# Bias fills of a DRAM scratch moved from the attention heads to the projection rounds, and one weight slab issued two heads later

**Trace summary.** One profiled execution on the slowest core, in us unless ns is written; L12 is line 12 of the kernel. 1 busy time (PEld: TensorE's weight loads), 2 busy tenths in 40 slices (PEclk: granted clock), 3 DMA queues, 4 the chain that ended last, 5 costly groups with the idle time before them and its releaser, 6 DMA issues.

```text
span 1735.3 us, 27203 instructions; the slowest of 8 cores (1718.8 to 1735.3 us)
## 1 busy us (share of the span) xinstructions
PE 1680.4 (97%) x9554; PEld 893.4 (51%) x9554; DVE 1141.2 (66%) x1275; ACT 756.8 (44%) x846; POOL 140.5 (8%) x172
## 2 busy tenths in 40 slices
PE   7999999999999989998999999999999999999997
PEld 3444444344433434443444485766758485766743
DVE  0744464347788868768886785756657575756757
ACT  2054454557777868767234322223131322223124
POOL 2010000100000000011032200000000000000000
PEclk9999999999999999999999999999999999999999
DMA  9998777734447352338577545444454545444454
GB/s 131 150 153 155 142 125 132 153 69 101 103 107 180 106 139 84 82 73 189 103 182 205 123 74 97 82 89 89 83 97 74 97 74 98 79 92 86 86 97 195
DMA packets 58442, 198.63 MB, mean 114 GB/s; under 512 B 8724, under 2 KB 8776, under 8 KB 53832
## 3 DMA queue, kind: packets, MB, share of 16 engines
q0 software_dynamic: 32912, 126.92, 43.2%
q1 hardware_dynamic: 25400, 69.98, 12.7%
HBM read 288.55 MB, written 35.23 MB: 187 GB/s over the span
## 4 chain that ended last, share of the span: by engine, by line
PE 79%; DMA 10%; DVE 5%; issue 2%; DVEq 2%; ACT 2%; POOL 0%; SPq 0%; ACTq 0%; POOLq 0%
PE ps L1150 22%; PE ps L1156 20%; PE ps L850 14%; PE ps L784 5%; PE ps L1129 5%; PE ps L1245 3%; PE ps L980 3%; PE ps L1045 3%; DMA H<-wvc 2%; DMA xbo_scr<-xpieces 2%; DMA xpieces<-bor 2%; DVE X L1765 2%; PE ps L775 1%; DMA den_scr<-rec 1%; ACT X L1396 1%
## 5 line engine op out<-in xcount | busy, mean ns | idle before, releaser
L1765 DVE TENSOR_TENSOR X<-X 128x1024 f32<-128x1024 f32 x224 | 274.5, 1225 | 91.2 <-ACT X L1396 79.9
L1396 ACT ACTIVATE X<-ps,neg_b 128x1024 bf16<-128x1024 f32 x256 | 284.5, 1113 | 110.8 <-PE ps L1045 86.2
L1470 ACT ACTIVATE ps<-ps 128x512 f32<-128x512 f32 x88 | 51.2, 582 | 300.2 <-PE ps L1156 186.4
L980 PE MATMUL ps<-X,H 128*128 128x512 bf16 x512 | 152.5, 379 | 7.8 <-ACT X L1321 3.6
L1045 PE MATMUL ps<-X 128*128 128x512 bf16 x480 | 143.0, 379 | 0.0
L784 PE MATMUL ps<-W,H 128*128 128x512 bf16 x448 | 136.6, 385 | 3.7 <-ACT X L1364 3.7
L850 PE MATMUL ps<-H,W 128*128 128x512 bf16 x560 | 126.9, 379 | 0.0
L1853 DVE TENSOR_TENSOR ps<-ps,H 128x512 f32<-128x512 f32 x88 | 61.5, 699 | 83.7 <-PE ps L1150 67.3
L1859 DVE TENSOR_TENSOR ps<-ps,H 128x1024 f32<-128x1024 f32 x32 | 39.4, 1233 | 98.0 <-PE ps L1150 98.0
L1464 ACT ACTIVATE H<-ps 128x512 f32<-128x512 f32 x88 | 52.3, 595 | 102.4 <-PE ps L1156 81.0
L1871 DVE TENSOR_TENSOR H<-ps,H 128x1024 f32<-128x1024 f32 x56 | 68.6, 1224 | 37.4 <-PE ps L1156 37.1
(11 more groups left out here) (265 smaller groups left out, 3021.7 us busy)
## 6 DMA issues: line engine op xcount, KB each, us to landing
H<-wu POOLq DMA_DIRECT2D x22, 1024.0 KB, 8.6
W<-wpair POOLq DMA_DIRECT2D x21, 1024.0 KB, 11.9
W<-wu POOLq DMA_DIRECT2D x20, 1024.0 KB, 8.4
b_bc<-wu POOLq DMA_DIRECT2D x20, 1024.0 KB, 8.2
H<-xtc POOLq DMA_DIRECT2D x16, 512.0 KB, 14.9
k_scr<-X SPq DMA_DIRECT2D x14, 512.0 KB, 9.4
X<-k_scr SPq DMA_DIRECT2D x14, 512.0 KB, 8.7
out<-H SPq DMA_DIRECT2D x7, 1024.0 KB, 3.9
```

The costliest lines, as they stand in the source:

```text
L980: ins = t.matmul(bank[4 + sc], v_blk(h // 4, tc)[:, half(h % 4, 128)], pbuf[n % 3][:, half(sc, 512)], start=(tc == 0), stop=(tc == 15))
L1396: a.activation(out=pbuf[n % 3], in_=pair[turn(h, tc) % 2], func=AF.Exp, bias=neg_b[:, h:h + 1]).then_inc(a_exp, 1)
L1765: v.tensor_add(acc, acc, pbuf[n % 3]).then_inc(d_acc, 1)
```

**Starting point.**

| what | value |
|---|---|
| median of 3 runs | 1733.33 us (1732.12 to 1737.02) |
| the profiled execution | 1737.0 us |
| its span, core 5 | 1735.3 us |
| spans of cores 0, 2, 4, 7 | 1721.9, 1723.9, 1718.8, 1724.0 us |
| spans of cores 1, 3, 5, 6 | 1732.3, 1734.5, 1735.3, 1734.6 us |
| PE busy on core 5 | 1680.4 us (97%) |
| DVE, ACT, POOL busy | 66%, 44%, 8% |
| HBM read and written | 288.55 MB, 35.23 MB |

**Reference program.**

```python
q = (x @ Wq.T + bq) * cos(rot); k = (x @ Wk.T + bk) * sin(rot); v = x @ Wv.T + bv
attn = softmax(einsum(q, k) / sqrt(128) * spiral_weight)
x1 = layernorm(x + (attn @ v) @ Wo.T + bo)
out = layernorm(x1 + gelu(x1 @ proj1.T + bias1) @ proj2.T + bias2)
```

**Patch.** The six fills of `x1_scr` are issued in rounds 12 to 17 of the first stage, behind the store of the round before, and no longer in heads 4 to 9 behind the load of the head's piece. The load of `wq_last[0]`, the slab of Wq for head 14, waits for `d_norm` 11 and no longer goes out right behind the slab of Wk for head 15.

```diff
             for r in range(NQ):
                 if r > 0:
                     store_heads(r - 1)
+                if 12 <= r < 18:
+                    e.dma_start(out=x1_scr[half(r - 12, 128), :],
+                                in_=b2r.to_broadcast([128, 2048])).then_inc(s_b2w, 16)
                 if r == 17:
                     e.wait_ge(s_st[0], 16 * 8)
                     e.wait_ge(s_st[1], 16 * 7)
@@
                     if h > 0:
                         e.wait_ge(s_xbo, 16 * h)
                     load_piece(h)
-                if 4 <= h < 10:
-                    e.dma_start(out=x1_scr[half(h - 4, 128), :],
-                                in_=b2r.to_broadcast([128, 2048])).then_inc(s_b2w, 16)
@@
             e.wait_ge(pe_av, 128)
             e.wait_ge(d_norm, 9)
             load(wk[1], wkt[1], s_wk[1])
+            e.wait_ge(d_norm, 11)
             load(wq_last[0], wqt[0], s_wq)
```

**After the run.** New time over old: 1.0045, so close to no change.

The changed kernel takes 1743.13 us, the kernel before 1734.53 us (medians of 9 runs each): ratio 1.0045, 95% interval 1.0031 to 1.0059. It is 8 us slower. In some executions the cores of one die run at a lower clock; the medians are over all runs, but each ratio and its interval leave those executions out, so differences are read from the ratios.

The account below looks back on a forecast made before the run. In the attention heads the tensor engine was taken as the bound. 1733.3 - 6 us won in the heads, with nothing put on the rounds, gave 1727 us; 1719 to 1736 in 8 of 10.

Parts of the forecast that it names:

- What the heads give back: Attention heads, slow core 5: 10.9 us of tensor engine waits for a head's last sum not inherent; 6 us expected back.
- The cost in the rounds: Rounds 12 to 17: a fill more should be hidden by pair loads issued two rounds ahead; nothing put on it.
- The lead: Rounds 12 to 17: pair loads are issued two rounds ahead of their use.
- The rival that the prediction named: Rounds 12 to 17: full DMA engines delay pair loads, about 2 us in four or five rounds; 1742 us; slower 0.11.
- The slowest core was taken as fixed: Heads: core 5 taken as slowest, core 4 as fastest; 6 us expected back on the slow cores.
- The slab: Load of the Wq slab beside head 9's bias load, moved later: more than a head until its use; no separate size.

**Why the prediction was wrong.**

The main cause of the outcome: the change put six fills (transfers of 1 MB of bias to a DRAM scratch), one in each of six successive rounds of 12.7 us, where they do not fit beside what the 16 DMA engines already do. The DMA share from 230 to 290 us went from 0.59 to 1.02 on the core that is now the slowest, stores of the K scratch took 28 and 36 us (6.6 in the median before), ScalarE waited 30.3 us for them, the tensor engine 17.7 us for ScalarE, and the tensor engine's granted clock was 0.77 of full speed in the mean from 330 to 360 us. That core ended its first head 23.1 us later. With only the six fills moved and the slab's load left in its place the kernel took 1743.05 us (ratio 1.0041), so the fills are the whole result. With the fills left out altogether it took 1723.7 us, 11 us less than the kernel before and 19 less than the changed one.

Point by point:

- **What the heads give back: the wait rightly picked, the size too small.** The prediction took the tensor engine's wait for the last sum of a head on the slow core (13.7 us against 2.8 on a fast one) and expected 6 of the 10.9 us back. The wait fell to 3.0, so nearly all 10.9 came back, and the stretch from the end of head 0 to the end of head 15 shrank by 12.3 us on that core (434.9 to 422.6). The argument for taking only half, that the fill stands behind the bias load in its queue and so can slow it only in part, was wrong in size: with the fills left out these heads took 421.1 us. Nor was this wait all that the fills cost there: on the three other slow cores it shrank by 5 to 7 us and the heads by 13.3 to 13.9. In what way a fill slows the small transfers of a slow core was not isolated.
- **The cost in the rounds: this step failed.** The prediction put nothing on it, because the loads of the weight pairs are issued two rounds ahead and the last fill goes out before the end of the stage. It had read a DMA share of 0.83 on the slow core in one window, from 290 to 310 us, where the last fill goes out, and did not add to it the time of a fill. By the shares and bytes with the fills and without them, a fill takes about 8 us of all 16 engines (an estimate; at least 5.2). A round had 5.2 us to give on a fast core (share 0.59 of 12.7 us) and 3.4 on the slow core (0.73), and from 290 to 310 us the share was 0.99 on a fast core before anything was moved there. So the fills piled up from round to round: the first landed after 14.5 us, the fifth after 34.2. The lead was overestimated too: a pair load is issued 16.7 us before the vector engine needs it, not two rounds (25 us).
- **It looked at one transfer only.** The pair loads did outrun their lead (19.7 us to land in the median, and VectorE waited 12.3 us for them on the slowest core), but while this went on the tensor engine stayed busy (59.34 of 60 us). What stopped it was the stores: they share SyncE's queue with the fills and with the loads of heads 0 and 1, and ScalarE writes a staging buffer again two rounds later. With the fills issued by ScalarE on its own queue, nobody waited for a store, but VectorE waited 29.8 us for pair loads on one core, and the kernel took 1733.4 us (ratio 0.999). So with another queue, and issues that were 5 to 10 us earlier, another transfer became the victim and about 10 us of the loss went away; the other 10, the difference to 1723.7 (ratio 0.9935), stayed with the same full engines.
- **The rival that the prediction named** (full DMA engines, 1742 us) gave the measured time nearly exactly, and rightly named full DMA engines; that the number agreed is luck, since the tensor engine stopped for late stores and not for late pair loads, and 12 to 14 us were won in the heads of the slow cores and not none.
- **The slowest core was taken as fixed.** The prediction reckoned from core 5. That core ended where it had ended (1735.4 us). The time was set by a core that had almost nothing to win in the heads and lost 23.1 us in the rounds.
- **The slab: right.** It was given no part in the sum beyond its start beside one bias load. With only the slab's load issued two heads later the ratio was 0.9998 (0.9987 to 1.0009).

It is the sum in each round that costs, and not the number of fills in the stage: with the same six fills in every second round from 6 to 16 the kernel took 1727.3 us, ratio 0.9965 (0.9952 to 0.9978). What it still lost, it lost in rounds 6 to 11, where the share rose from 0.74 to 1.02. One thing was not separated from this: with the fills spread out, none stands in round 17 any more, right ahead of the loads of the first two heads. The first late store was issued ahead of that fill (279.89 us, the fill at 293.04); for the second, which took 36 us, the place of the last fill may have its part.

**What to carry to other kernels.**

Before moving a transfer into a stage, do the sum for the DMA engines as for any other engine: share of the stage on every core, plus the engine time of the transfer over the stage's period; above 1 the excess piles up from round to round (here 0.59 + 8 / 12.7 = 1.2), and the victim is whatever has the shortest lead, often a store that frees a buffer. Read the sum on fast and slow cores alike, since the slowest core after need not be the slowest before. Take the lead of a load from the trace, as the time from its issue to the first instruction that reads it. Where the sum is over 1, spread the transfers over more rounds before looking for another place; here another queue brought back about half of the loss and changed who waited.

**What the runs showed of the hardware.**

- One core of each pair 0/1, 2/3, 4/5, 6/7 was slower than the other, and which one changed from execution to execution of the same kernel: in the profiled one of the kernel before, cores 1, 3, 5, 6 (1732 to 1735 us against 1719 to 1724), in another of its executions cores 0, 3, 5, 6 (1726.6 to 1733.7 us against 1716.4 to 1722.9). Over 17 executions of it the two cores of a pair differed by 7.5 to 15.9 us. The difference shows in transfers: in the kernel before, with no fill in flight, the pair loads landed in 11.9 us in the median on core 5 and in 9.1 on core 0. In the profile of the kernel without fills the gap was 2.5 to 5.6 us. The reason of the pairing was not tested.
- With the fills issued from ScalarE's queue and not from SyncE's, the median moved by 10 us (1743.1 to 1733.4) at the same bytes and the same full engines; the issues were also 5 to 10 us earlier. The Trainium skill says on the page DMA: Bandwidth & Descriptors, section Issuing engines are not separate DMA queues, that transfers of all issuing engines run on the same 16 DMA engines and that issuing from several "will only save the time on the sequencer it takes to initiate the DMA". The share of 1.00 to 1.02 in both kernels agrees with the first half. The 10 us are more than issue time: issuing a fill took SyncE 0.5 to 0.9 us. How much of them is the queue and how much the earlier issue was not separated.
- A fill of 1 MB took about 8 us of all 16 DMA engines beside the other traffic (an estimate from 25.8 us and 3.4 MB). Beside the fills the loads of GpSimd's queue took more of the engines' time for nearly the same bytes: 60.4% for 4.56 MB from 230 to 290 us, against 47.6% for 4.49 MB without fills.
